# Attention in a vision tower: order of the work at the image turn, and of the last output projection

### What does this kernel compute?

```python
def _L0_attn_ref(x, W_qkv, W_out):          # x: (4, 256, 192), normalised
    qkv = (x @ W_qkv.T).reshape(B, T, 3, NUM_HEADS, DIM_HEAD)      # 12 heads of 64
    q, k, v = (qkv[:, :, i].transpose(0, 2, 1, 3) for i in range(3))
    logits = jnp.einsum('bhtd,bhsd->bhts', q, k) / SCALE
    att = jax.nn.softmax(logits, axis=-1)
    o = jnp.einsum('bhts,bhsd->bhtd', att, v)
    cat = o.transpose(0, 2, 1, 3).reshape(B, T, NUM_HEADS * DIM_HEAD)
    return cat @ W_out.T
...
h = h + _L0_attn_ref(_layernorm(h, axis=-1), L0_attn_W_qkv, L0_attn_W_out)
h = h + _L0_ffn_ref(_layernorm(h, axis=-1), ...)   # begins with: logits = flat @ Wr
```

### What was edited?

At the image turn, TensorE makes the scores of the next image's pair 1 ahead of its key 2, and ScalarE and VectorE take their steps in the order that follows from it. At step 5 ScalarE copies the turned probabilities ahead of the turned rows, and VectorE makes the rest of the turned rows in step 6, behind the maximum. In the last image the output projection's pairs 0 to 3 run in steps 6, 7, 8 and 10, pair 4 behind step 11, and pair 5 behind the logits of tiles 0 and 1, which stood behind the projection. Bank 7 holds the projection from step 6 on, so the second turn of the rows of the second block goes to bank 0.

```diff
-        X2_BANK = (6, 7, 6, 1)
+        X2_BANK = (6, 0, 6, 1)
...
             # TensorE, image(b, last), step hd
                     if hd == 2 * AHEAD - 1 and not last:
                         pe.wait_ge(v_ready, 4 * b + 4)
                         turn_x(b + 1)
+                    if hd in (6, 7, 8) and last:
+                        project_out_pair(hd - 6)
+                    if hd == 10 and last:
+                        project_out_pair(3)
                     if hd:
                         turn_probs(b, hd)
...
                 if not last:
+                    scores(b + 1, 1)
                     project_k(b + 1, AHEAD - 1)
-                    scores(b + 1, 1)
                     values(b, PAIRS - 1)
                     turn_probs(b + 1, 0)
                 else:
 
-                    pe.wait_ge(o_ready, PAIRS * B - 1)
-                    project_out_part(0, 4, range(PAIRS - 1))
+                    project_out_pair(PAIRS - 2)
                     values(b, PAIRS - 1)
+                    pe.wait_ge(raw_split, 1)
+                    pe.wait_ge(wr_split, 2)
                     pe.wait_ge(x2_lo_ready, 2)
-                    project_out_part(1, 7, range(PAIRS - 1))
+                    logits((0, 1))
                     pe.wait_ge(o_ready, PAIRS * B)
                     project_out_part(0, 4, (PAIRS - 1,)).then_inc(oproj_done, 1)
                     project_out_part(1, 7, (PAIRS - 1,)).then_inc(oproj_done, 1)
+
+            def project_out_pair(p):
+
+                if p == 0:
+                    pe.wait_ge(k_ready, PAIRS * B)
+                    pe.wait_ge(v_ready, 4 * B)
+                pe.wait_ge(o_ready, PAIRS * (B - 1) + p + 1)
+                project_out_part(0, 4, (p,))
+                project_out_part(1, 7, (p,))
...
             # turn_x2(q)
+                if q == 1:
+                    pe.wait_ge(exp_done, HEADS * B - 2)
...
-            pe.wait_ge(raw_split, 1)
-            pe.wait_ge(wr_split, 2)
             pe.wait_ge(x2_lo_ready, 3)
-            logits((0, 1))
             pe.wait_ge(resid_done, NT - 1)
             shared_part(0, 0)
...
             # ScalarE, image(b, last), step hd
+                    if hd:
+                        copy_probs(b, hd)
                     if hd == 2 * AHEAD - 1 and not last:
                         sc.wait_ge(proj_done, HEADS * (b + 1))
                         copy_x(b + 1)
-                    if hd:
-                        copy_probs(b, hd)
...
                 if not last:
                     copy_k(b + 1, AHEAD - 1)
+                    exps(b + 1, 2)
                 copy_o(b, PAIRS - 1)
                 if not last:
-                    exps(b + 1, 2)
                     copy_probs(b + 1, 0)
...
             # VectorE, image(b, last), step hd
+                    if hd == 2 * AHEAD and not last:
+                        rest_x(b + 1)
                     tick(2)
...
-                    if hd == 2 * AHEAD - 1 and not last:
-                        rest_x(b + 1)
...
                 if not last:
+                    head_max(b + 1, 2)
                     rest_k(b + 1, AHEAD - 1)
-                    head_max(b + 1, 2)
                     head_norm(b + 1, 1)
```

More of the change, by code:

```diff
@@ L723, in _, with logits @@
             pe.wait_ge(wq_hi_ready, 2)
+            def logits(tiles):
+                for t in tiles:
+                    rows = slice(t * P, (t + 1) * P)
+                    x = product_by_token(bank[:, 0, t * EXPERTS:(t + 1) * EXPERTS], x2_hi[:, :, rows], x2_lo[:, :, rows], wr)
+                return x
             pe.wait_ge(wq_split, 1)
@@ L817, in _ @@
             image(B - 1, True)
[L820 to L824, removed]
             def hidden(n, weights, m, x_hi, x_lo, cols, w):
```

### Where does the old version spend its time?

The page is one execution under the profiler, slowest core; times in us unless marked ns, Lnnn a source line. Parts: engine busy times, 40 slices in busy tenths (PEclk is TensorE's granted clock), DMA queues, the critical chain, the costliest instruction groups (busy, mean ns, idle before and its releaser), DMA issues.

```text
span 410.6 us, 7120 instructions
## 1 busy us (share of the span) xinstructions
PE 374.0 (91%) x2471; PEld 311.9 (76%) x2471; DVE 237.7 (58%) x683; ACT 173.8 (42%) x463; POOL 144.7 (35%) x129
## 2 busy tenths in 40 slices
PE   0996896999999999999799999999999999999985
PEld 0654665867877787787587777989989999899884
DVE  2600556888497578658947799524366474484420
ACT  1162135577578757848735431012223232232221
POOL 7777101234355234000003035502453533634214
PEclk9996699699999999999999999999999999999999
DMA  8970000000446200000000011258425627433012
GB/s 191 346 288 5 2 1 2 1 2 10 121 163 234 86 0 0 0 2 1 2 0 2 1 46 70 91 158 323 114 93 176 217 75 243 160 107 84 10 16 24
DMA packets 14826, 35.55 MB, mean 87 GB/s; under 512 B 3728, under 2 KB 10368, under 8 KB 13520
## 3 DMA queue, kind: packets, MB, share of 16 engines
q1 hardware_dynamic: 8656, 24.73, 18.0%
q0 software_dynamic: 6144, 10.48, 10.2%
HBM read 27.48 MB, written 7.75 MB: 86 GB/s over the span
## 4 chain that ended last, share of the span: by engine, by line
PE 71%; DVE 10%; POOL 8%; issue 5%; ACT 4%; DMA 1%; ACTq 0%; POOLq 0%; DVEq 0%
PE bank L990 11%; PE bank L511 8%; POOL g L381 7%; PE bank L515 5%; PE bank L512 5%; PE bank L514 5%; PE bank L513 5%; PE bank L711 5%; PE bank L683 4%; PE bank L695 4%; PE bank L907 4%; PE bank L796 4%; DVE wins L1596 2%; ACT prob L1101 1%; POOL out_tokens L476 1%
## 5 line engine op out<-in xcount | busy, mean ns | idle before, releaser
L1182 ACT ACTIVATE gate<-bank 128x320 f32<-128x320 f32 (+1 forms) x60 | 28.2, 470 | 81.6 <-PE bank L515 81.4
L1499 DVE TENSOR_TENSOR he<-gate,bank 128x320 f32<-128x320 f32 x48 | 23.4, 488 | 59.9 <-ACT gate L1182 59.9
L990 PE MATMUL bank<-w2e,he 128*128 128x192 f32 (+1 forms) x288 | 50.0, 330 | 2.0 <-issue 1.1
L476 POOL DMA_INDIRECT out_tokens<-ye,wn x24 | 36.6, 1525 | 38.6 <-ACT ye L1215 30.2
L990 PEld LDWEIGHTS bank<-w2e,he 128*128 128x128 f32 (+1 forms) x288 | 43.5, 172 | 6.9 <-issue 4.8
L1101 ACT ACTIVATE prob<-bank,negmax 128x256 f32<-128x256 f32 x96 | 44.5, 472 | 6.8 <-DVE negmax L1368 6.8
L1368 DVE TENSOR_REDUCE negmax<-bank 128x2 f32<-128x512 f32 x48 | 32.9, 685 | 11.5 <-PE bank L683 11.3
L486 POOL TENSOR_SCALAR we<-raw 128x3072 fp32r<-128x3072 f32 x6 | 16.5, 2751 | 52.5 <-PE bank L515 45.9
L381 POOL DMA_INDIRECT g<-in_x,idx_s x32 | 31.2, 976 | 10.4 <-issue 9.5
L695 PE MATMUL bank<-ident,prob 128*128 128x128 f32 x192 | 30.3, 281 | 3.1 <-ACT prob_t L1110 3.0
L1376 DVE TENSOR_SCALAR prob<-prob,rinv 128x256 f32<-128x256 f32 x96 | 30.7, 362 | 1.7
(11 more groups left out here) (232 smaller groups left out, 881.5 us busy)
## 6 DMA issues: line engine op xcount, KB each, us to landing
raw<-in_w SPq DMA_DIRECT2D x8, 1536.0 KB, 7.0
w2e<-in_w SPq DMA_DIRECT2D x6, 576.0 KB, 5.8
slots_in<-empty POOLq DMA_DIRECT2D x4, 645.0 KB, 3.4
xd<-slots_in SPq DMA_DIRECT2D x8, 258.0 KB, 4.9
raw<-in_w POOLq DMA_DIRECT2D x4, 384.0 KB, 3.5
w2e<-in_wqkv SPq DMA_DIRECT2D x1, 1152.0 KB, 7.5
wq_rest<-in_wqkv SPq DMA_DIRECT2D x1, 1152.0 KB, 10.0
w2e<-in_w POOLq DMA_DIRECT2D x2, 576.0 KB, 5.6
```

The lines of the kernel that those rows point to most:

```text
L476: nc.gpsimd.indirect_dma_start(out=out, out_offset=bass.IndirectOffsetOnAxis(ap=wn[0:rows, par, s, 1:2].bitcast(I32), axis=0), in_=ye[0:ro ...
L990: t = mm(bank[0:rows, 2 + (3 * par + s) % 2, 0:D], he[:, m, s * P:s * P + rows], w2e[:, par, m], start=(m == 0), stop=(m == FM - 1))
```

### What were the times without the change?

| | |
|---|---|
| time, median of 3 runs | 409.62 us (409.5 to 411.85) |
| the profiled execution's own time | 412.71 us |
| its span | 410.6 us |
| TensorE matmul busy | 374.0 us (91%) |
| VectorE busy | 237.7 us (58%) |
| ScalarE busy | 173.8 us (42%) |
| GpSimd busy | 144.7 us (35%) |
| chain that ended last, by engine | PE 71%, DVE 10%, POOL 8%, issue 5%, ACT 4% |

### Did it help?

New time over old: 0.9932, so faster.

| | before | after |
|---|---|---|
| time, median | 409.76 us (6 runs, 409.34 to 411.85) | 407.28 us (6 runs, 406.25 to 408.77) |
| ratio to before | | 0.9932, 95% interval 0.9911 to 0.9952 |
| the profiled execution's own time, its span | 412.71, 410.6 us | 407.07, 405.0 us |
| first turn of the next image's rows to the last turn of rows of the second block | 131.72 us | 128.79 us |
| TensorE's waits from 80 to 235 us, for the copied probabilities and for the query's rest | 3.0, 2.2 us | 0.6, 1.8 us |

A forecast was written before the change was run, and what follows sets the result against it. The prediction took TensorE to bound the kernel through the four images. Two turn savings of 0.5 us, three times (3.0 us), plus 1.0 us at the end made 4.0, kept as 3.7: 405.9 us, between 404.0 and 408.8.

The forecast's parts named there:

- The three terms of the forecast: Savings at the image turn from the scores' move and the copies' order, and in the last image: together 4.0 us.
- Scores ahead of key 2: Image turn: 0.9 us of TensorE work fills a query wait of about 0.5 us; 0.5 us saved, three times.
- Turned probabilities ahead of turned rows: Image turn, ScalarE: copying probabilities first frees their next turn about 0.5 us sooner; 0.5 us saved, three times.
- The forecast's case of a slower kernel: Four pairs delay the last heads by 2.8 us, later rows' rest holds the query 0.6 us each turn: 411.1 us.
- 0.3 us back for a wait that returns: Whole kernel: of 4.0 us summed savings 3.7 were kept, as a wait may come back in part elsewhere.
- The last image: End of kernel: VectorE's closing chain starts about 1.6 us sooner, a pair costs about 0.6 us; 1.0 us left.

### Why was the prediction right in direction and too large in size?

**The main cause.** The kernel became faster because TensorE, busy for 302 of the 314 us from 86 to 400 us before the change, waits less at the three image turns. The measure is the stretch from the first turn of the next image's rows to the last turn of rows of the second block, 131.7 us before; its clock was the full one in both traces. With the turn's reordering alone it fell to 129.2 us, and the time to 0.9951 of before (0.9925 to 0.9977); with the last image's reordering alone it fell by 0.48 us only, at a ratio of 0.9984 (0.9964 to 1.0004). The largest single part is the scores of the next image's pair 1 ahead of its key 2: alone it took 1.80 us off. The forecast was 405.9 us, 3.7 us less; measured were 407.28 against 409.76 us, 2.5 us less by the medians and 2.8 by the ratio. The three terms of the forecast, 1.5, 1.5 and 1.0 us, measured 1.80, 0.75 and 0.48 us by themselves. That the first came out larger hides part of what the other two lacked.

**Scores ahead of key 2: 1.5 us forecast, 1.80 measured.** TensorE waited about 0.49 us in each turn for the query's rest before it could make key 2. The first product of key 2 in the third image, before:

```profile
173.14 0.60 PE L695 MATMUL bank<-ident,prob 128*128 128x128 f32 x4
174.23 0.39 PE L511 MATMUL bank<-xt_hi,wq 128*128 128x256 f32 x1 [0.49 <-DVE qs L1359]
```

With 0.9 us of scores in that place the wait is gone, and each of the three turns is 0.57 to 0.64 us shorter. That is more than the wait shown, as the profile models the ends of products: by the starts, the next product comes 1.09 us behind the turn of probabilities here, and 0.53 us behind it with the scores first, so 0.56 us are gone. The mechanism was right, the size a little low.

**Turned probabilities ahead of turned rows: 1.5 us forecast, 0.75 measured.** This is the first term that was mis-sized. The forecast took 0.5 us off in each turn by copying the turned probabilities on ScalarE ahead of the turned rows. TensorE's wait for that copy did fall by 0.49 us, from 0.68 to 0.19. But two steps later TensorE needs the next query's rest from VectorE, and that came no sooner. TensorE's two waits, in the third image, before (the wait for the probabilities) and after (the one for the query):

```profile
160.21 0.63 PE L695 MATMUL bank<-ident,prob 128*128 128x128 f32 x4 [0.68 <-ACT prob_t L1110]
```

```profile
159.45 0.38 PE L511 MATMUL bank<-xt_hi,wq 128*128 128x256 f32 x1 [0.24 <-DVE qs L1372]
```

VectorE's timeline from the rows' rest or the maximum to the query's rest, in the same image, before:

```profile
159.61 0.69 DVE L1353 TENSOR_TENSOR xt_lo<-bank,xt_hi 128x512 fp32r<-128x512 f32 x1 [0.98 <-ACT xt_hi L1077]
160.22 0.68 DVE L1368 TENSOR_REDUCE negmax<-bank 128x2 f32<-128x512 f32 x1
...
162.32 1.07 DVE L1376 TENSOR_SCALAR prob<-prob,rinv 128x256 f32<-128x256 f32 x2
163.32 0.41 DVE L1359 SCALAR_TENSOR_TENSOR qs<-bank,qs 128x256 fp32r<-128x256 f32 x1
```

and after:

```profile
155.28 0.69 DVE L1381 TENSOR_REDUCE negmax<-bank 128x2 f32<-128x512 f32 x1 [0.93 <-PE bank L683]
155.89 0.68 DVE L1366 TENSOR_TENSOR xt_lo<-bank,xt_hi 128x512 fp32r<-128x512 f32 x1
...
158.00 1.06 DVE L1389 TENSOR_SCALAR prob<-prob,rinv 128x256 f32<-128x256 f32 x2
158.98 0.41 DVE L1372 SCALAR_TENSOR_TENSOR qs<-bank,qs 128x256 fp32r<-128x256 f32 x1
```

The row is gapless both times, and it takes 4.12 us before (159.61 to 163.73) and 4.11 us after (155.28 to 159.39). Counted from the turn of the rows (157.59 and 153.31 us), it starts at 2.02 us before and 1.97 after, and the query's rest starts at 5.73 us before and 5.67 after: it hardly came sooner. So about half of the 0.49 us came back as a wait for the query, of 0.26 and 0.24 us in the second and third image; in the first image, where that wait stood at 0.73 us already, it grew to 1.14 and took 0.41 us. From the turn of the rows to the product that needs the query's rest, TensorE took 6.46 us before and 6.14 after in the third image, and 7.25 and 7.20 in the first. With the query's rest put first in VectorE's row, its wait fell from 1.6 to 0.3 us, which shows that VectorE's other work held it back; but 1.2 us of waits for the next key appeared and the stretch grew by 0.46 us. The forecast's case of a slower kernel had the query held 0.6 us in each turn by the rows' rest, later on VectorE. The query was not made later, counted from the turn of the rows; TensorE came sooner to it. The step that failed was to read a 0.68 us wait as free to take, without asking what else would be ready at that time. The forecast kept 0.3 us back for a wait that returns; in this term alone half of 1.5 us was lost.

**The last image: 1.0 us forecast, as 1.6 gained and 0.6 lost; 0.48 measured alone.** This is the second term that was mis-sized, on both sides.

- The gain behind the last turn of probabilities, that of step 11, was 1.33 us and not 1.6: from that turn to VectorE's closing chain, the residual and the second layer norm, 211.63 - 206.20 = 5.43 us before, 205.98 - 201.88 = 4.10 after. The two ends, before and then after:

```profile
206.20 0.60 PE L695 MATMUL bank<-ident,prob 128*128 128x128 f32 x4
...
211.63 0.36 DVE L1400 TENSOR_TENSOR h<-bank,h 128x192 f32<-128x192 f32 x1 [3.90 <-PE bank L796]
```

```profile
201.88 0.60 PE L695 MATMUL bank<-ident,prob 128*128 128x128 f32 x4
...
205.98 0.36 DVE L1413 TENSOR_TENSOR h<-bank,h 128x192 f32<-128x192 f32 x1 [2.58 <-PE bank L817]
```

The forecast took 2.8 us for the sixteen of 24 projection pieces that leave, from durations that overlap (1.79 + 2.54 us for all). By their starts the 24 pieces took 3.96 us, and the eight that stay 1.51 up to VectorE's start, so 2.45 us left; the logits, now ahead of the last pair, put 1.14 us back.

- The loss was 0.87 us, not 0.6: from the turn of probabilities in step 5 to that in step 11 the last image took 13.17 us before and 14.04 after. In step 6 TensorE had waited 0.62 us, and the pair there delayed the turn behind it by 0.06 us. The pair in step 7 met hardly a gap: the turn behind it came 0.57 us later, and the scores of heads 10 and 11 came 0.54 us later. At the turn of rows in step 10 the delay still was 0.53 us, and the wait of 1.25 us ahead of that turn stayed: pair 3 was issued behind the turn that waits and ran behind it, at 199.19 us. That brought the delay to 0.87 us. With pair 1 put into step 9 and pairs 2 and 3 into step 10, each ahead of the turn of rows, the steps took 13.17 us as before the change, the stretch fell to 127.9 us, and the time to 405.72 us, 0.9906 of before (0.9888 to 0.9924). So the place of the pairs, and not the work, cost the 0.87 us; what each pair by itself costs is read from the trace and was not run.

The forecast's case of a slower kernel did not come: it needed the four pairs to cost 2.8 us in full, and they cost 0.87.

### What carries over to other kernels?

When a wait is taken away, work out when the operands of the products behind it will be ready as well: the engine comes to them sooner, and if they are not, the wait comes back there. Here three times 0.49 us less of one wait were worth 0.75 us. Work that fills a wait must stand ahead of the instruction that waits, in the order of its own engine; where there is no wait, or behind it, the same work is a delay (0.87 us here, and nothing once it was moved). Size moved work by the differences of starts, not by durations of pipelined products, which overlap.

### What did the runs show of the hardware?

Two profiled executions can differ in their opening by about as much as the change is worth: the granted clock from 30 to 55 us was 0.73 in the one before and 0.86 in the one after, with the same work up to there; from 55 to 86 us it was 0.89 and 0.94, and at the first turn of the next image's rows the two stood 2.7 us apart, while the change took 2.93 us off the stretch behind it.

In the profiled execution of the kernel with three projection pairs ahead of the waiting turns, the granted clock fell once in the middle of the kernel. TensorE by stretch in that execution (length, busy time and number of instructions, granted clock, DMA share, GB/s):

```profile
205.00:210.00 5.00, 4.69 (x30) 0.99 0.00 0
210.00:213.00 3.00, 2.55 (x8) 0.50 0.03 5
213.00:220.00 7.00, 6.82 (x34) 0.98 0.00 0
```

From 210 to 213 us it was 0.50, the lower level of 1.2 GHz. TensorE had been busy for 4.69 of the 5 us before; at the fall stood ten products of 8 columns and, behind them, a wait of 0.65 us. The four turns of rows took 1.09 us there instead of 0.63; the stretch of the experiments ends where they start, at 210.45 us. The changed kernel runs the same products there, with a wait of 0.66 us, at a clock of 1.00. The execution with the fall took 406.46 us, the kernel's other three 405.68 to 405.75. What makes the difference was not tried.
